# Two-layer graph attention: another encoding of the edge matrices, and one chunk of them taken from the mask

**Trace summary.** How to read it: one execution, slowest core, us unless ns; L and a number is a source line. 1 busy time by engine, 2 the same in 40 slices (tenths; PEclk the granted TensorE clock), 3 DMA queues, 4 the chain that set the end, 5 groups by cost and what they waited for, 6 DMA issues and landing times.

```text
span 551.0 us, 20016 instructions; the slowest of 8 cores (540.0 to 551.0 us)
## 1 busy us (share of the span) xinstructions
PE 466.4 (85%) x8982; PEld 422.0 (77%) x8982; DVE 436.4 (79%) x764; ACT 366.8 (67%) x496; POOL 265.4 (48%) x337
## 2 busy tenths in 40 slices
PE   2883599999997959799999999899989997878770
PEld 2761488998987949689899998798979886868770
DVE  0008668567799669988698899997997999999995
ACT  0255366766665398788677777999865877978604
POOL 0005249333276253744333685865424959674313
PEclk9995599999987668788888899999999997988895
DMA  8606991112005000000000000000000002110003
GB/s 234 213 1 161 288 311 45 41 40 79 2 10 146 2 3 4 1 3 2 2 2 3 3 3 4 2 2 2 3 3 2 2 4 77 42 40 2 3 4 152
DMA packets 11013, 26.84 MB, mean 49 GB/s; under 512 B 1200, under 2 KB 3376, under 8 KB 10672
## 3 DMA queue, kind: packets, MB, share of 16 engines
q1 hardware_dynamic: 9824, 23.92, 14.2%
q10 hardware_dynamic: 1104, 1.64, 1.0%
HBM read 21.37 MB, written 4.19 MB: 46 GB/s over the span
## 4 chain that ended last, share of the span: by engine, by line
PE 41%; DVE 40%; ACT 7%; issue 5%; DMA 3%; POOL 3%; ACTq 0%; POOLq 0%; DVEq 0%
PE acc L946 20%; PE wide L982 9%; DVE neg L709 8%; DVE pos L716 7%; PE misc L969 5%; DVE sums L732 4%; ACT neg L464 4%; DMA weight<-in_W 3%; DVE xs L788 3%; DVE o L757 3%; DVE total L742 3%; DVE y_parts L722 2%; PE wide L969 2%; DVE xs L771 2%; PE acc L982 2%
## 5 line engine op out<-in xcount | busy, mean ns | idle before, releaser
L464 ACT ACTIVATE neg<-s_ps,sd 128x1024 fp8e4<-128x1024 f32 x253 | 267.1, 1121 | 53.2 <-PE s_ps L919 53.2
L946 PE MATMUL acc<-y_parts,pos 128*128 128x65 f16 x4096 | 186.0, 200 | 24.5 <-DVE pos L716 15.8
L946 PEld LDWEIGHTS acc<-y_parts,pos 128*128 128x128 fp8e4 x4096 | 165.8, 102 | 44.8 <-DVE pos L716 17.6
L946 PE MATMUL acc<-y_parts,neg 128*128 128x65 f16 x4096 | 182.1, 199 | 0.0
L946 PEld LDWEIGHTS acc<-y_parts,neg 128*128 128x128 fp8e4 x4096 | 157.0, 101 | 0.0
L384 POOL TENSOR_TENSOR y<-h_ones,uvpq 128x260 f32<-128x260 f32 x128 | 118.0, 947 | 80.8 <-DVE y_parts L722 60.5
L709 DVE SCALAR_TENSOR_TENSOR neg<-neg,mask 128x512 int32<-128x512 int32 x128 | 96.2, 752 | 19.3 <-ACT neg L464 18.7
L716 DVE TENSOR_TENSOR pos<-neg,mask 128x512 int32<-128x512 int32 x128 | 108.9, 851 | 2.9
L392 POOL TENSOR_TENSOR y_parts<-y,y_parts 128x260 f16<-128x260 f32 x64 | 55.2, 882 | 69.6 <-ACT y_parts L472 69.6
L732 DVE TENSOR_TENSOR sums<-acc,uvpq 128x390 f32<-128x390 f32 (+1 forms) x97 | 49.1, 506 | 39.4 <-PE acc L946 39.1
L982 PE MATMUL wide<-weight,xT 128*128 128x272 f32 x160 | 46.6, 440 | 1.8 <-DMA weight<-in_W 1.8
(11 more groups left out here) (113 smaller groups left out, 439.0 us busy)
## 6 DMA issues: line engine op xcount, KB each, us to landing
adj_rows<-in_adjT SPq DMA_DIRECT2D x16, 512.0 KB, 8.4
xs<-in_x SPq DMA_DIRECT2D x8, 512.0 KB, 8.8
out_x<-xs SPq DMA_DIRECT2D x8, 512.0 KB, 2.9
xT<-in_xT SPq DMA_DIRECT2D x4, 512.0 KB, 11.8
xs<-in_xT SPq DMA_DIRECT2D x4, 512.0 KB, 14.8
weight<-in_W SPq DMA_DIRECT2D x3, 512.0 KB, 18.4
neg<-in_W0T ACTq DMA_DIRECT2D x1, 1024.0 KB, 9.4
adj_rows<-in_W1T SPq DMA_DIRECT2D x1, 1024.0 KB, 5.3
```

The lines of the kernel that those rows point to most:

```text
L464: nc.scalar.activation(neg[G % 2][:, t, :], s_ps[:, :], ACT.Sign, bias=sd[graph(u)][:, t, H + h:H + h + 1], saturate=False).then_inc(signe ...
L946: last = nc.tensor.matmul(acc[bank % ACCS][:, at:at + KD], edge[:, t, cols], y_parts[G % 2][:, k, t, part], start=(t == 0 and part == 0), ...
```

**Old kernel.**

| what | value |
|---|---|
| median of 3 runs | 550.93 us (548.91 to 550.99) |
| the profiled execution, its own time | 553.0 us |
| its span, slowest core (all cores) | 551.0 us (540.0 to 551.0) |
| TensorE matmuls busy | 466.4 us (85%) |
| VectorE busy | 436.4 us (79%) |
| ScalarE busy | 366.8 us (67%) |
| GpSimd busy | 265.4 us (48%) |
| granted TensorE clock, slowest core (all cores) | 0.882 (0.882 to 0.937) |

**Task.**

```python
h = jnp.einsum('bnf,hfo->bhno', x, W)            # layer 0: the same with W_proj
s1 = jnp.einsum('bhno,ho->bhn', h, a1)
s2 = jnp.einsum('bhno,ho->bhn', h, a2)
e = jax.nn.leaky_relu(s1[..., :, None] + s2[..., None, :], negative_slope=ALPHA)   # layer 0: + b_att
mask = (adj > 0)[:, None, :, :]
attn = jax.nn.softmax(jnp.where(mask, e, NEG_INF), axis=-1)
h_prime = jnp.einsum('bhnm,bhmo->bhno', attn, h)  # layer 0: relu of it
```

**Patch.** ScalarE now writes a step, `relu(-2^40 (s + d))` in fp8 without saturation, where it wrote a sign: zero for a positive score, and all exponent bits for a negative one. The mask holds -2^-5, so that a plain and of the two gives `neg` as +2^-5, and the xor gives `pos` as -2^-5; the row factor of `pos` is negated to match. VectorE computes `d * -2^40` once for each unit. In the last unit (layer 1, graph 1) the xor of the last chunk is left out, and TensorE adds mask times v and neg times v in its place.

```diff
--- before.py
+++ after.py
@@ -46,8 +46,8 @@
 SLOPE = 0.2
 EPS = 1e-5
 TINY = 2.0 ** -126
-EDGE = 2.0 ** -6
-SIGN_TO_EDGE = 4
+EDGE = 2.0 ** -5
+STEEP = -2.0 ** 40
 TOP = 2.0 ** 15
 SLACK = 1.03
 LEAST = 2.0 ** -100
@@ -61,6 +61,7 @@
 SCORES = slice(HALF, HALF + 2 * H)
 HIGH = slice(HALF + 2 * H, D + 2 * H)
 ACCS = 4
+MASK_CHUNKS = ((), (), (), (3,))
 TILE_HALVES = (slice(0, T // 2), slice(T // 2, T))
 ADJ_BUFS = 4
 V_SIGNS = 3
@@ -101,6 +102,7 @@
         x_sq = sb("x_sq", [P, 2, PAIR * F * P], bf16)
         h_ones = [sb(f"h_ones{q}", [P, T, H, KD], fp32) for q in range(B)]
         sd = [sb(f"sd{q}", [P, T, 2 * H], fp32) for q in range(B)]
+        d_steep = [sb(f"d_steep{q}", [P, T, H], fp32) for q in range(B)]
         sT = [sb(f"sT{q}", [P, N], bf16) for q in range(B)]
         s_parts = sb("s_parts", [P, T, P], bf16)
         s_rest = sb("s_rest", [P, T, H], fp32)
@@ -253,6 +255,13 @@
 
         def layer(u):
             return u // B
+
+        def by_mask(G, c):
+
+            return c in MASK_CHUNKS[layer(G // H) * B + graph(G // H)]
+
+        def xors_before(G, c):
+            return sum(not by_mask(g, k) for g in range(G + 1) for k in range(NCHUNK if g < G else c))
 
         def signs_by_act(G, tiles):
 
@@ -461,8 +470,8 @@
 
                     act.wait_ge(s_rows, G + 1)
                     wait(act, attended, T * (G - 1))
-                nc.scalar.activation(neg[G % 2][:, t, :], s_ps[:, :], ACT.Sign,
-                                     bias=sd[graph(u)][:, t, H + h:H + h + 1], saturate=False).then_inc(signed, 1)
+                nc.scalar.activation(neg[G % 2][:, t, :], s_ps[:, :], ACT.Relu, bias=d_steep[graph(u)][:, t, h:h + 1],
+                                     scale=STEEP, saturate=False).then_inc(signed, 1)
 
             def high_part(G, k):
 
@@ -613,7 +622,7 @@
             def copy_mask(g, t):
 
                 dve.wait_ge(adj_in[t % ADJ_BUFS], 16 * (T // ADJ_BUFS * g + t // ADJ_BUFS + 1))
-                nc.vector.tensor_scalar(mask[g][:, t, :], adj_rows[:, t % ADJ_BUFS, :], 0, EDGE,
+                nc.vector.tensor_scalar(mask[g][:, t, :], adj_rows[:, t % ADJ_BUFS, :], 0, -EDGE,
                                         ALU.is_gt, ALU.mult, saturate=False).then_inc(mask_copied, 1)
 
             def guard_a(u):
@@ -665,6 +674,7 @@
                 dve.wait_ge(guard, G_ARGS * u + G_TOP)
 
                 wait(dve, exps, u)
+                nc.vector.tensor_scalar(d_steep[q][:, :, :], d, STEEP, None, ALU.mult)
                 nc.vector.tensor_tensor(args[:, 2], d, top, ALU.subtract)
                 nc.vector.tensor_tensor(zt[:, :, :], s, top, ALU.add).then_inc(guard, 1)
                 dve.wait_ge(guard, G_ARGS * u + G_ZT)
@@ -682,6 +692,8 @@
                 vq = uvpq[graph(u)][:, 2:4].rearrange("p k t h -> p (k t h)")
                 dve.wait_ge(exps, u + 1)
                 dve.wait_ge(bounds, 4 * u + 3)
+                pos_rows = uvpq[graph(u)][:, 0].rearrange("p t h -> p (t h)")
+                nc.vector.tensor_scalar(pos_rows, pos_rows, -1.0, None, ALU.mult)
                 nc.vector.tensor_scalar(vq, vq, scale[graph(u)][:, 0:1], None, ALU.mult).then_inc(factors, 1)
 
             def sign_tile_v(t):
@@ -689,7 +701,7 @@
                 dve.wait_ge(s_rows_v, 1)
                 for k, bank in enumerate(FIRST_ROWS):
                     z = nc.vector.tensor_scalar(neg[0][:, t, k * 512:(k + 1) * 512], bank[:, :], sd[0][:, t, H:H + 1],
-                                                None, ALU.add, saturate=False)
+                                                0.0, ALU.add, ALU.is_lt, saturate=False)
                 z.then_inc(signed_v, 1)
 
             def edge_words(G, c):
@@ -706,13 +718,15 @@
                     dve.wait_ge(mask_copied, CHUNK * (c + 1))
                 if G == H and c == 0:
                     dve.wait_ge(mask_copied, 2 * T)
-                nc.vector.scalar_tensor_tensor(n32, n32, SIGN_TO_EDGE, m32, ALU.logical_shift_right,
-                                               ALU.bitwise_and).then_inc(neg_made, 1)
+                made = nc.vector.tensor_tensor(n32, n32, m32, ALU.bitwise_and)
+                made.then_inc(edges if by_mask(G, c) else neg_made, 1)
 
             def pos_edges(G, c):
 
+                if by_mask(G, c):
+                    return
                 n32, p32, m32 = edge_words(G, c)
-                dve.wait_ge(neg_made, NCHUNK * G + c + 1)
+                dve.wait_ge(neg_made, xors_before(G, c) + 1)
                 nc.vector.tensor_tensor(p32, n32, m32, ALU.bitwise_xor).then_inc(edges, 1)
 
             def low_part_q(G):
@@ -937,15 +951,18 @@
                     pe.wait_ge(lo_v, G + 1)
                     pe.wait_ge(lo_q, G + 1)
                 cols = slice(it * P, (it + 1) * P)
-                for k, edge in enumerate((pos[G % 2], neg[G % 2])):
+                for k in range(2):
                     for t in range(T):
                         if it == 0 and k == 0 and t % CHUNK == 0:
                             pe.wait_ge(edges, NCHUNK * G + t // CHUNK + 1)
                         at = (it - first) * W2 + k * KD
-                        for part in range(PARTS):
-                            last = nc.tensor.matmul(acc[bank % ACCS][:, at:at + KD], edge[:, t, cols],
-                                                    y_parts[G % 2][:, k, t, part],
-                                                    start=(t == 0 and part == 0), stop=(t == T - 1 and part == PARTS - 1))
+                        n, m = neg[G % 2][:, t, cols], mask[graph(G // H)][:, t, cols]
+                        matrices = (n,) if k else (m, n) if by_mask(G, t // CHUNK) else (pos[G % 2][:, t, cols],)
+                        for x, edge in enumerate(matrices):
+                            for part in range(PARTS):
+                                last = nc.tensor.matmul(acc[bank % ACCS][:, at:at + KD], edge, y_parts[G % 2][:, k, t, part],
+                                                        start=(t == 0 and x == 0 and part == 0),
+                                                        stop=(t == T - 1 and x == len(matrices) - 1 and part == PARTS - 1))
                 last.then_inc(attended, 1)
 
             def turn_x(u, t):
```

**Estimate beforehand.** The prediction took VectorE to set the last unit's pace (busy 19.41 and 19.59 of 20 us). It summed 6.8 - 1.6 - 1.2 = 4.0 us off, kept 3.4, and forecast 547.5 us, 542.0 to 553.0 eight times in ten.

**After the run.** The kernel now needs 0.77% less time.

The changed kernel took 546.83 us (median of 4 runs, 545.76 to 547.60) beside 550.66 us before: a ratio of 0.9923, 95% interval 0.9906 to 0.9940. Timed once more on another chip it gave 0.9919 (0.9887 to 0.9952). The ratios leave out executions in which one die was disturbed. So the change saves 0.8%, about 4 us.

The account below looks back on a forecast made before the run.

Parts of the forecast that it names:

- The main cause: Last unit, where VectorE sets the pace: the last chunk's xor left out in eight heads, 0.845 us each, 6.8 us saved.
- TensorE may start one instruction earlier: Last chunk of each head in the last unit: TensorE need not wait for the xor; no saving counted.
- The plain and costs what the shift-and-and cost: VectorE's edge instructions: a plain and replaces the shift-and-and of the same shape; no change in time counted.
- The way in which the kernel would have ended at 557 us: VectorE's and costs the xor's 845 ns: 83 ns times 128, 10.6 us more; the strongest way to the other side.
- The added matmuls: TensorE, last unit: 32 more per head, 1.04 us each head, idle time absorbing seven; about 1.2 us in the last.
- The two small instructions: VectorE, two added tensor_scalar instructions for each of four units, 0.195 us each: 1.6 us in all, near the path.
- Waits for ScalarE: Last unit, ScalarE busy 16.15 of 20 us: some saving turns into waits, so 3.4 of 4.0 us is kept.

**Why the prediction was right.**

Predicted were 547.5 us in a range of 542 to 553; measured were 546.83. The prediction's sum was: eight xors off VectorE, less two small instructions for each unit, less the added matmuls of the last head, less a little lost to waits for ScalarE.

The lengths below are read between VectorE's reciprocals, of which each head has one. Seven head periods, from the last head of the third unit to the next to last head of all, make up most of the last unit; the last head follows.

- **The main cause, rightly named:** VectorE sets the pace of the last unit, and has eight xors less there. The seven head periods took 89.3 to 89.5 us before and 83.9 after (84.3 on one core). VectorE was busy for 86.7 us of them before and for 81.2 after. With eight dead xors of the same shape put back, whose result nobody waits for, VectorE was busy for 86.6 us again, the periods took 88.8, and the kernel took as long as before (ratio 1.0003, interval 0.9976 to 1.0031). The xors were put at 6.8 us, from a mean of 0.845 us. The seven of these periods stood for 6.4 us where they were, and VectorE's busy time fell by only 5.5, as other instructions came to stand beside GpSimd's work in their place. The seven periods gave 5.4 us, and the unit ahead of them, in whose last head the first of the eight xors was made, gave another 1.0: 115.05 us before, 114.08 after on cores with a like clock. Together 6.4.
- **That TensorE may start one instruction earlier** was named and not priced. With the dead xors in place, and so with VectorE as busy as before, 0.5 us of the gain remained, and in it is also what the higher clock gives. What the early start gives beside the quicker VectorE no run took apart.
- **The plain and costs what the shift-and-and cost:** 752 ns both before and after, while the xor stayed at 851. The gap between the means of the shift-and-and and the xor before (762 and 845 ns) was put down to GpSimd's work beside them, and that was right: the same xor takes 0.69 us with no GpSimd multiply beside it and 1.00 beside one. The way in which the kernel would have ended at 557 us, an and at the xor's price, did not come.
- **The added matmuls** were put at 1.2 us in the last head and at nothing in the seven others. On most cores both held, the slowest among them: the last head went from 13.28 to 14.44 us, and with the added matmuls taken out it was 13.27 again and the seven periods stayed at 83.9. On two of eight cores it was 13.35 and 14.12 us with them. The reason given, that the last head's matmuls are fully on the path, was too coarse. Only its first pair of tiles came later (5.15 us after the last of the seven periods, 3.98 before); the three other pairs kept their 9.3 us. With the dead xors in place the same matmuls cost the last head nothing (13.27 us), and with every xor kept and waited for they cost it 0.5 to 0.6 us (13.76 to 13.91). What they cost is TensorE's lag behind VectorE as the last head begins, and that changed with how late VectorE is and with which of its instructions TensorE waits for. That it came to 1.2 us here was not derived from this and is in part luck.
- **The two small instructions** were the term with the wrong size: 1.6 us expected on the path. They are busy for 1.9 us in all (309 and 172 ns in the mean, four times each). In the traces the new encoding shows 0.4 us at the first head's reciprocal, part of it a longer stop of VectorE that was not explained, and about 0.1 in each of two later units. The kernel's times can't decide it: with the new encoding alone the kernel took 1.0029 of before, with an interval of 0.9995 to 1.0063 that holds zero and 1.6 us alike.
- **Waits for ScalarE** were given 0.6 us. VectorE's idle time before its and, from 440 to 530 us, is 1.1 us both before and after; no such loss is seen.
- So the terms added up to 4.0 us and, as sized by the traces, come to some 4.7: 6.4 for the xors, less 0.5 for the encoding in the first two units (the 6.4 is net of the third's), less 1.2. The kernel gained 3.8 us in the first timing and 4.3 in the second, as the slowest core sets its time. In that second timing the mean over all cores fell by 5.3 us and that of the slowest core by 4.3. In the first two units some cores have a granted clock of 0.93 to 0.94 where others have 0.96 to 0.98, and are about 7 us behind as the last unit begins (436.7 against 429.7 us in one execution of the changed kernel); cores differ so without the change too. The predicted figure was close in part by luck, because a term too large (the small instructions) stood against this loss, which it did not count.

The clock was not the cause, though it rose from 0.90 to 0.96 over the seven periods. With the added matmuls and every xor kept it was 0.94 and they took 88.9 to 89.8 us; with eight xors less and no added matmuls it was 0.92 and they took 83.9. The Trainium skill, "TensorE: Matmul & The Clock Gate", section "Part 1: The HAM clock gate (the "warmup" mystery)", says that the throttled clock is the default and that activity releases it. The trace agrees: from 440 to 530 us, with more matmuls in the same stretch (2168 against 1868) and 3.6 us of waits for the edges where there were 10.2, the granted clock is higher.

**What to carry to other kernels.**

Where one engine is busy for 97% of a stage and another for 83% (87.2 and 75.1 of 90 us here before), taking an instruction from the first at the price of work on the second paid nearly the instruction's own time (the seven xors stood for 6.4 us, and the seven periods became 5.4 shorter), and the second engine's added work was free until the stage ended. Price that end apart: there the second engine may be the one that is late, by its lag at that moment and not by all its added work. A mean in a profile's row holds what ran beside the instruction, so a gap between two forms is no price of the form until they have stood in the same place.

**What was not expected of the hardware.**

- An xor of two int32 inputs in SBUF (128x512) takes 0.69 us with no GpSimd multiply beside it and 1.00 beside GpSimd multiplies of which four take 3.71 us. It ran from 475.30 to 476.30 us while the four ran from 474.10 to 477.81, so it did not stand still until they were done. To take away instructions that stand beside GpSimd's work moves others there: a later xor took 1.11 us where it had taken 0.68.
- The granted clock over the seven head periods was 0.90 before, 0.94 with the added matmuls alone, 0.96 with the dead xors, 0.96 in the changed kernel, and 0.92 in the changed kernel without the added matmuls. The periods took 89.5, 89.7, 88.8, 83.9 and 83.9 us: they followed VectorE's work, not the clock.
- In one execution, eight cores with the same program and the same amount of data end 7 us apart (536.5 to 543.7 after) and 11 us apart (540.0 to 551.0 before). In the profile before, cores 0 and 1 were granted 0.81 from 240 to 310 us, where core 2 of the same die had 1.00, and their second unit took 117.03 us beside 111.98. The lengths of the last unit used above are the same on those two cores as on the others to within 0.2 us.
